# Cross-attention with a routed feed-forward layer: early weights split on VectorE, bias added later, loads of two batches moved

## The edit

VectorE sets the slots 2 and 3 of `ks` and `qs` to zero at its start (GpSimd keeps 0 and 1). The low parts of the six early weights are made by VectorE in chunks 1 to 3, two in each, ahead of its wait for the queries of the chunk. GpSimd adds the bias of all four chunks only when the last chunk is normalised. The loads of the stack and the keys of slot 2 (the third batch) are issued ahead of the first row of maxima, those of slot 3 behind the stores of chunk 3 as before; the first batch's fill of `sorted_x` with zeros goes behind the first stores.

```diff
+ZERO_BY_POOL = 2
...
             store_queries(0)
+            sp.wait_ge(zero_made, 1)
+            fill(0)
             store_queries(1)
...
             store_queries(2)
             load_keys(1, 1)
             load_stack(1, 1, 0)
-            sp.wait_ge(fill_made, STACKS)
+            load_keys(2, 2)
+            load_stack(2, 2, 0)
+            sp.wait_ge(fill_made, ZERO_BY_POOL)
+            sp.wait_ge(late_zero, 1)
             load_row(0, 0)
             store_queries(3)
-            for b in (2, 3):
-                load_keys(b, b)
-                load_stack(b, b, 0)
+            load_keys(3, 3)
+            load_stack(3, 3, 0)
             sp.wait_ge(k_lo_made, HALVES * NC)
...
-                if first(b):
-                    sp.wait_ge(zero_made, 1)
-                for half in range(TOKEN_HALVES):
-                    sp.dma_start(xs_t[half][:, bass.ds(FILL * b, FILL), :], ...).then_inc(filled, 16)
+                if not first(b):
+                    fill(b)
...
-            def cut_lo(u):
-                pool.wait_ge(w_hi, u + 1)
-                pool.tensor_tensor(Wu[u][:, 1, :], raw_of(u), Wu[u][:, 0, :].bitcast(f32), ALU.subtract)\
-                    .then_inc(w_lo, 1)
-                if u + 2 < EARLY:
-                    load_early(u + 2)
...
             for slot in range(STACKS):
-                pool.memset(ks[slot][:].bitcast(f32), 0.0).then_inc(ks_zero, 1)
-                pool.wait_ge(ks_zero, slot + 1)
-                pool.memset(qs[slot][ROWS:P, :].bitcast(f32), 0.0).then_inc(fill_made, 1)
-                pool.wait_ge(fill_made, slot + 1)
+                if slot < ZERO_BY_POOL:
+                    pool.memset(ks[slot][:].bitcast(f32), 0.0).then_inc(ks_zero, 1)
+                    pool.wait_ge(ks_zero, slot + 1)
+                    pool.memset(qs[slot][ROWS:P, :].bitcast(f32), 0.0).then_inc(fill_made, 1)
+                else:
+                    pool.wait_ge(late_zero, 1)
                 pool.affine_select(...).then_inc(ks_ready, 1)
...
             pool.wait_ge(bias_in, 16)
+            for c in range(2):
+                pool.wait_ge(xn_made, CT * (c + 1))
+                for u in CUTS[c + 1]:
+                    load_early(u)
+
             for c in range(NC):
-                pool.wait_ge(xn_made, CT * (c + 1))
+                pool.wait_ge(xn_made, NB)
                 here = xres[:, c * CT:(c + 1) * CT, :]
                 pool.tensor_tensor(here, here, bias..., ALU.add).then_inc(bias_added, 1)
-                for u in CUTS[c]:
-                    cut_lo(u)
...
+            for slot in range(ZERO_BY_POOL, STACKS):
+                dve.memset(ks[slot][:].bitcast(f32), 0.0)
+                ins = dve.memset(qs[slot][ROWS:P, :].bitcast(f32), 0.0)
+            ins.then_inc(late_zero, 1)
...
+            def low_early(u):
+                dve.wait_ge(w_hi, u + 1)
+                dve.tensor_tensor(Wu[u][:, 1, :], raw_of(u), Wu[u][:, 0, :].bitcast(f32), ALU.subtract)\
+                   .then_inc(w_lo, 1)
...
                 keys_lo(c, 1)
+                if c > 0:
+                    for u in CUTS[c - 1]:
+                        low_early(u)
                 for half in range(HALVES):
                     dve.wait_ge(q_hi_made, HALVES * c + half + 1)
```

More of the change, by code:

```diff
@@ L250, in build @@
         ident_zero, ident_made, fill_made = sem("ident_zero"), sem("ident_made"), sem("fill_made")
-        ks_zero, ks_ready = sem("ks_zero"), sem("ks_ready")
+        ks_zero, ks_ready, late_zero = sem("ks_zero"), sem("ks_ready"), sem("late_zero")
         ks_in = [sem(f"ks_in{i}") for i in range(STACKS)]
@@ L399, in store_queries, with fill @@
                     store(c, half, 1)
+            def fill(b):
+                for half in range(TOKEN_HALVES):
+                    sp.dma_start(xs_t[half][:, bass.ds(FILL * b, FILL), :],
+                                 zero[:].unsqueeze(1).broadcast_to([P, FILL, D])).then_inc(filled, 16)
             store_queries(0)
+            sp.wait_ge(zero_made, 1)
+            fill(0)
             store_queries(1)
@@ L428, in sp_batch @@
                     load_keys(b + STACKS - 1, (slot + STACKS - 1) % STACKS)
-                if first(b):
-                    sp.wait_ge(zero_made, 1)
-                for half in range(TOKEN_HALVES):
-                    sp.dma_start(xs_t[half][:, bass.ds(FILL * b, FILL), :],
-                                 zero[:].unsqueeze(1).broadcast_to([P, FILL, D])).then_inc(filled, 16)
+                if not first(b):
+                    fill(b)
             batches(sp, sp_batch)
```

## The computation

```python
# x, ctx: (16, 128, 256); 32 query heads and 8 key heads of width 8; 16 experts, 4 for each token
def layer(x, ctx):
    x = x + attention(layernorm(x), ctx, ctx, Wq, Wk, Wv, Wfc) + bfc   # softmax over 128 keys, scaled by 8 ** -0.5
    return x + ffn(layernorm(x))

def ffn(xt):
    probs = softmax(xt @ w_router)
    top_w, top_i = top_k(probs, 4); top_w = top_w / sum(top_w)
    moe = sum over the 4 experts e of top_w * ((silu(xt @ we1[e]) * (xt @ we3[e])) @ we2[e])
    shared = (silu(xt @ ws1) * (xt @ ws3)) @ ws2
    return shared / 5 + moe * 4 / 5
```

## Where the time went without the edit

| | |
|---|---|
| time, median of 3 runs | 506.9 us (503.22 to 506.95) |
| the profiled execution | 504.15 us, span 502.4 us |
| mean granted clock of TensorE | 0.923 |
| busy share: TensorE, VectorE, ScalarE, GpSimd | 82%, 72%, 57%, 60% |
| busy tenths of TensorE in the first eight of 40 slices of the span | 3, 8, 6, 9, 8, 7, 4, 8 |
| SyncE's wait for the first row of maxima (from 62.4 to 67.1 us) | 4.7 us |
| the second row of maxima: made, issued, landed | 75.8, 82.83, 86.1 us |

### One profiled run, no edit

One profiled execution on the slowest core, in us unless ns is written; L12 is line 12 of the kernel. 1 busy time (PEld: TensorE's weight loads), 2 busy tenths in 40 slices (PEclk: granted clock), 3 DMA queues, 4 the chain that ended last, 5 costly groups with the idle time before them and its releaser, 6 DMA issues.

```text
span 502.4 us, 10424 instructions
## 1 busy us (share of the span) xinstructions
PE 413.8 (82%) x3180; PEld 330.6 (66%) x3180; DVE 360.2 (72%) x800; ACT 288.0 (57%) x459; POOL 302.9 (60%) x237
## 2 busy tenths in 40 slices
PE   3869874889989898867599859998998988989951
PEld 2435532666666666546488749898998878978841
DVE  4887671999999999887777845666544766745664
ACT  1634553898998989975234435565665555653220
POOL 8555414899999999950777777700005755007772
PEclk9997875899999999978859988999999999999995
DMA  8556345354543543343443255865556887654342
GB/s 285 186 188 227 139 160 170 111 169 141 164 143 121 168 128 129 129 159 127 146 149 135 95 190 181 275 186 165 170 188 210 263 246 236 191 169 127 100 142 84
DMA packets 74759, 84.04 MB, mean 167 GB/s; under 512 B 7136, under 2 KB 64352, under 8 KB 74720
## 3 DMA queue, kind: packets, MB, share of 16 engines
q1 hardware_dynamic: 67280, 63.87, 39.0%
q0 software_dynamic: 6624, 19.15, 12.2%
q10 hardware_dynamic: 816, 0.52, 0.4%
HBM read 39.99 MB, written 41.68 MB: 163 GB/s over the span
## 4 chain that ended last, share of the span: by engine, by line
PE 32%; DVE 28%; DMA 15%; issue 9%; POOL 6%; SPq 4%; ACT 3%; DVEq 1%; POOLq 0%
DMA xb<-sorted_x 12%; DVE mx L805 7%; PE psU L1511 7%; PE psYB L1530 5%; POOL xn L752 4%; PE psX L1489 4%; PE psST L1293 3%; PE psS L1212 3%; DVE osum L899 2%; POOL gat_more L752 2%; DVE Wex L971 1%; ACT yb L635 1%; PE psY L1400 1%; SPq L379 1%; DMA xres<-in_x 1%
## 5 line engine op out<-in xcount | busy, mean ns | idle before, releaser
L730 POOL TENSOR_TENSOR plo<-p,phi 128x1024 f16<-128x1024 f32 x63 | 133.9, 2146 | 24.3 <-ACT p L555 23.2
L805 DVE TENSOR_REDUCE mx<-psS 128x4 f32<-128x512 f32 x128 | 83.4, 684 | 14.2 <-PE psS L1212 14.1
L741 POOL DMA_INDIRECT sorted_x<-xn,idx x64 | 66.5, 1040 | 39.0 <-DVE idx L1039 19.8
L752 POOL DMA_INDIRECT xn<-sorted_y,idx x44 | 44.6, 1014 | 71.4 <-DMA sorted_y<-yb 55.3
L553 ACT ACTIVATE phi<-psST 128x1024 f16<-128x1024 f32 x64 | 65.7, 1027 | 25.1 <-PE psST L1293 24.7
L1511 PE MATMUL psU<-Wex,xbhi 128*128 x376 | 72.0, 289 | 0.8 <-DVE xblo L1134 0.8
L555 ACT ACTIVATE p<-psST 128x1024 f32<-128x1024 f32 x64 | 65.7, 1027 | 0.0
L1212 PE MATMUL psS<-ks,qs 96*128 96x512 f32 x128 | 55.9, 483 | 10.4 <-DVE mx L805 5.5
L1511 PEld LDWEIGHTS psU<-Wex,xbhi 128*128 128x128 f32 x376 | 60.2, 197 | 1.0 <-issue 1.0
L1511 PE MATMUL psU<-Wex,xblo 128*128 x188 | 54.2, 288 | 0.0
L1293 PE MATMUL psST<-qs,ks 128*128 128x512 f32 x128 | 45.6, 438 | 7.1 <-DMA qs<-mrow 6.3
(11 more groups left out here) (206 smaller groups left out, 985.7 us busy)
## 6 DMA issues: line engine op xcount, KB each, us to landing
sorted_x<-zero SPq DMA_DIRECT2D x32, 384.0 KB, 3.2
xb<-sorted_x SPq DMA_DIRECT2D x46, 256.0 KB, 3.3
sorted_y<-yb SPq DMA_DIRECT2D x46, 256.0 KB, 2.4
q_scratch<-qhl SPq DMA_DIRECT2D x24, 256.0 KB, 2.4
qs<-q_scratch SPq DMA_DIRECT2D x32, 192.0 KB, 3.0
W_raw<-in_W SPq DMA_DIRECT2D x14, 384.0 KB, 4.4
W_raw<-in_W POOLq DMA_DIRECT2D x6, 384.0 KB, 4.1
cT<-in_ctxT SPq DMA_DIRECT2D x4, 512.0 KB, 10.6
```

The lines of the kernel that those rows point to most:

```text
L730: pool.tensor_tensor(plo[r][:], p32[r][:], phi[r][:], ALU.subtract).then_inc(plo_made, 1)
L741: pool.indirect_dma_start(xs_dram[half], bass.IndirectOffsetOnAxis(ap=idx[:, b, k:k + 1], axis=0), xn2[:, b, :], None).then_inc(scattered[ ...
L752: pool.indirect_dma_start(gat[b % GATS][:, k * D:(k + 1) * D], None, ys_dram[half], bass.IndirectOffsetOnAxis(ap=idx[:, b, k:k + 1], axis=0))\
L805: dve.tensor_reduce(mx[slot][:, :, g // GH, g % GH], psS[g % 2][:].rearrange("p (q t) -> p q t", q=QUADS), AX, ALU.max).then_inc(max_made, 1)
```

## Measured

Change in run time: -3.8%.

The kernel became faster: 490.84 us median of 4 executions (483.55 to 494.39) against 506.68 us (503.22 to 506.95). The ratio leaves out the executions that lie over 1.5% above the fastest of their kernel, which keeps 483.55 and 489.56 us of the changed kernel: 0.9618 with a 95% interval from 0.9494 to 0.9742, that is 487.3 us. A second series of the same kernel (the first experiment) gave 0.9713, from 0.968 to 0.9746, that is about 14.6 us of 507.94.

The account below looks back on a forecast made before the run. Up to the second batch, a chain with little overlap was taken as the bound: VectorE's small steps, then SyncE's queue issues. Prologue 6.5 to 8 us plus queue about 6 made 13 us, giving 494 us, between 488 and 500.

Parts of the forecast that it names:

- The excess of the three holds, about 10.5 us: Prologue: three VectorE steps of 2.19, 5.11 and 3.93 us need only 0.2 to 0.3; the change removes the excess.
- Costs of 3 to 4 us in the prologue: VectorE's added splits and memsets and the block of biases take back part of 10.5 us, leaving 6.5 to 8.
- the memsets: At VectorE's start, the memsets it takes over cost up to 1 us.
- the splits in chunk 3: Chunk 3 has no VectorE wait to hold its two added splits, which costs 2 us.
- the longer hold of chunk 3's cast: Four biases back to back for 9.5 us may hold the casts of chunk 3's values for about 1 us.
- The splits of chunks 1 and 2: Two splits of about 0.95 us each fit into each chunk's VectorE wait of 1.96 us.
- About 6 us from the third batch's loads and the first fill: SyncE's queue: issues of 3.49, 1.29 and 0.99 us leave the gap between first and second row for earlier waits.
- The gain kept to the end: After the prologue: the 13 us together last to the kernel's end, since the later stages follow one another.
- The bias moved back: GpSimd's bias additions, with its splits, were said to prolong VectorE's three steps; moving them was to remove these collisions.

Follow-up runs that it names:

- the first experiment: The changed kernel run once more with nothing edited: six executions, median 492.34 us, ratio 0.9713 (0.968 to 0.9746) against the kernel before.

## Looking back

### Why the prediction was right in its direction and off in one size

The prediction was 494 us, from 488 to 500, against a first measured ratio of 0.9618, or 487.3 us, just below the range. The main cause of the gain is as forecast. Before the change GpSimd's splits of the early weights, with the bias next to them, held three short steps of VectorE in the prologue for 2.19, 5.11 and 3.93 us, which now take 0.16, 0.17 and 0.29; and two rows of maxima stood 15.72 us apart in SyncE's queue, now 9.89. The second row is issued 15.2 us earlier, and six further executions of the changed kernel gave a ratio of 0.9713, about 14.6 us, which lies inside the range. With splits and bias put back on GpSimd the three holds returned (2.33, 5.11 and 4.01 us) and the kernel took 501.95 us against 492.34.

The Trainium skill's page "SBUF — State Buffer", section "Who interferes with whom", says that a VectorE instruction with two inputs in SBUF contends with a GpSimd instruction that reads SBUF, that one in a mode of two ports contends with GpSimd as well, and that a reduction does not on this chip. The traces agree in what is held: a product of two tiles in SBUF (2.19 us), a sum with a constant (5.11) and a cast (3.93), all from SBUF to SBUF, lasted until GpSimd's splits and biases beside them ended, while reductions from PSUM took their usual 1.28 us for two beside two splits of 3.57 us, and the statistics of x, with one input in SBUF, took their usual 1.39 us beside a split (26.09 to 27.48 us, the split from 25.97 to 27.79). In which mode the sum and the cast ran, no trace here shows.

Point by point:

- **The excess of the three holds, about 10.5 us, as all that the prologue gets back: the step that was mis-sized.** The three stretches of the prologue that hold them shrank by 12.68 us. The sum had no term for TensorE's clock behind the waits that the holds made. TensorE had waited 4.7 us for VectorE, and behind that its clock was granted at 0.50, so that chunk 2's keys took 3.70 us instead of 1.88 and VectorE then waited for them. With the wait filled by matmuls in the old kernel, the keys took 1.93 us and the stretch shrank by 1.34 us: that is the clock's part of the 6.26 us saved there, and the hold the other 4.92. The remaining 0.7 us lies in the next stretch (4.34 saved, 3.64 of excess), where chunk 3's keys took 2.56 us before, at a granted clock of 0.73, and 1.88 after; this was not measured apart.
- **Costs of 3 to 4 us in the prologue.** They came to 3.3: the memsets 0.5 (forecast: up to 1), the splits in chunk 3 1.82 and the longer hold of chunk 3's cast 1.05 (forecast 2 and 1). The splits of chunks 1 and 2 fitted into VectorE's waits, which went from 1.96 to 0.23 us. The prologue kept 9.4 us, not 6.5 to 8 (the forecast's own terms, 10.5 less 3 to 4, give 6.5 to 7.5).
- **About 6 us from the third batch's loads and the first fill, moved in SyncE's queue from between the two rows to ahead of the first.** The second row came 5.8 us closer behind the first. It now waits 0.8 us for its issue, where it had waited 7. With the old order put back the row came 6.5 us later, and the median rose by 2.8 us in four executions, with overlapping intervals; so the 6 us are shown at the row, and not in the time.
- **The gain kept to the end.** Of the 15.2 us at the second row, 14.7 were there at the first load of sorted tokens in one execution and 11.7 in another, and six executions gave about 14.6 in the time. It was kept as far as this spread lets one see.
- **The rest of the first ratio.** The first profiled execution gained another 5.9 us behind that load, where the diff touches nothing: that part took 208.1 us before, 202.2 in this execution and 208.0 in another of the same kernel. It varies by executions, and the first ratio rested on two of them, so this part is luck. This is why 487.3 us lay beyond a sum that fell short by 2 us only.
- **The bias moved back.** The forecast counted it as part of the cure. Put back into its chunks alone, it left the kernel at 490.92 us (a ratio of 0.9726, against 0.9713) and the first row at 57.65 us, against 57.73 with the late biases: it brought back one hold of 2.27 us and freed a cast that the late biases held for 2.01. The splits' move is what counts: with the bias in its chunks it brought the first row from 67.39 to 57.65 us. The issues of the weights' loads moved with the splits, and were not tried apart.

### What to carry to other kernels

A short step that takes microseconds in the timeline may be held by a neighbour, as three were here: look at what the engine beside it runs until the step ends, and move that work, not the step. The price of such a hold can be more than its excess where TensorE waits behind it: here its next matmuls ran at a granted clock of 0.50, which added 1.3 us to a hold of 4.9. Filling that wait with unread matmuls in the old kernel did not bring the row of maxima forward (68.63 us against 67.11), since the next hold was longer and the clock fell again behind later waits. Measure a gain at a landmark right behind the change (here a row issued by the queue, which repeated within 0.03 us in two executions of one kernel) before believing the end, whose last stages varied by 6 us.

### What the runs showed of the hardware that was not expected

A held step is not always let in when the GpSimd instruction beside it ends. With only the splits back on GpSimd, of four biases in one block, three in a row each let one VectorE step through at its end (2.15, 2.44 and 2.31 us for three steps in a row). But the step of 5.11 us in the kernel before, taken up at 27.93 us while GpSimd issued a load, waited through a split that began at 28.32, GpSimd's issue of a load at 30.06 and a bias that ended at 33.01, all of which began after it had been taken up. With five and two unread matmuls in TensorE's waits of that kernel it was the same: from 42.35 us for 5.09 us, through a split, a load's issue and a bias that ended at 47.40. The hold of 3.93 us in the kernel before, taken up at 45.22, outlasted the split beside it (44.30 to 46.13), a load's issue and a bias up to 48.99. In all three a load's issue stood between a split and a bias. Such an issue alone did not keep a step out: with only the splits back, a cast taken up at 28.32 beside a split was through at 30.00, while GpSimd issued a load (from 29.76) with no further split or bias behind it. What part the loads have in it was not tried.
